# Sums of the attention values and the gate's differences move to PSUM, with a new order of the slots

### What is the reference?

```python
x = windowed_attention_and_3x3_conv(x)       # two window attentions, fused 1x1 conv, 3x3 conv, batch norm, relu
t = tokens(x); t = t + gelu(ln(t) @ fc1.T) @ fc2.T          # an MLP on 256 tokens of each image
# causal attention with rotary positions, 16 heads of 16, sequences of 256 tokens
t = t + attention(ln(t), w_qkv, w_out)
# eight experts, the best two of each token
logits = x_flat @ gate_w.T
weights, indices = jax.lax.top_k(logits, 2)
weights = jax.nn.softmax(weights, axis=-1)
combine = zeros((T, 8)).at[arange(T)[:, None], indices].add(weights)
for e in range(8):
    out = out + combine[:, e:e + 1] * (x_flat @ expert_w[e].T)
```

### What does the change do?

In `weigh`, VectorE writes the sum of the products' two parts back into PSUM, over the low parts, where it wrote it to the SBUF tile `mid`; the product with the reciprocals then reads PSUM and one SBUF tile. TensorE waits for that last product before it writes the bank anew, where it waited for the sum. In `gate_logits`, the scores stay in PSUM beside their SBUF copy, and one subtraction of all pairs, written to PSUM, takes the place of the two comparisons; `is_equal` and `is_gt` against zero come in the two operations that followed them. They lie in the bank of the experts with odd numbers, so expert 1 waits for step 4 of the gate and not for step 1. The lists of slots are new, and so are the numbers that place the first slots of the attention among those of the MLP; the attention's list now has `moe_statistics` and `moe_normalise` at its end with lag 0, and `qkv_normalise` a slot earlier (lag -4).

```diff
--- before.py
+++ after.py
@@ -157,19 +157,19 @@
 MLP, QKV, MOE = range(3)
 IN_MLP = 4
 MLP_SLOT = [
-    ("mlp_normalise", 3), ("mlp_base", 5), ("tokens", 2), ("load", 1), ("mlp_channels", 3), ("statistics", 6),
-    ("widen", 4), ("mlp_low", 3), ("narrow", 5)]
-FILL_FROM, FILL_SLOT, FILL_END = 6.75, 2.0, 62.5
+    ("load", 0), ("mlp_channels", 2), ("statistics", 5), ("widen", 3), ("mlp_low", 2), ("mlp_base", 1),
+    ("mlp_normalise", 1), ("narrow", 4), ("tokens", 0)]
+FILL_FROM, FILL_SLOT, FILL_END = 4.75, 1.8, 158.0
 IMAGE_SLOT = [
-    ("qkv_normalise", -3), ("moe_statistics", 1), ("maxima", -1, 1), ("values", -2), ("moe_normalise", 1),
-    ("attend", 0, 0), ("maxima", -1, 2), ("norm_channels", 1), ("split", 0, 0), ("attend", 0, 1), ("split", 0,
-    1), ("logits", 1), ("store", 1), ("expert", 1, 0), ("qkv_channels", -3), ("qkv_low", -3), ("attend", 0, 2),
-    ("maxima", -1, 3), ("split", 0, 2), ("expert", 1, 1), ("attend", 0, 3), ("expert", 1, 2), ("weigh", 0, 0),
-    ("split", 0, 3), ("maxima", -1, 4), ("attend", 0, 4), ("rotate", -3, 0), ("expert", 1, 3), ("weigh", 0, 1),
-    ("split", 0, 4), ("attend", 0, 5), ("maxima", -1, 5), ("expert", 1, 4), ("expert", 1, 5), ("weigh", 0, 2),
-    ("split", 0, 5), ("rotate", -3, 1), ("expert", 1, 6), ("weigh", 0, 3), ("expert", 1, 7), ("out_channels",
-    0), ("shifts", -1), ("shift_rows", -1), ("stack", -3), ("out_split", 0), ("rotated_low", -3), ("maxima", -2,
-    0), ("out_project", 0)]
+    ("maxima", -1, 2), ("attend", 0, 0), ("norm_channels", 1), ("split", 0, 0), ("attend", 0, 1), ("logits", 1),
+    ("qkv_channels", -3), ("split", 0, 1), ("expert", 1, 0), ("attend", 0, 2), ("split", 0, 2), ("qkv_low", -3),
+    ("maxima", -1, 3), ("expert", 1, 1), ("attend", 0, 3), ("weigh", 0, 0), ("expert", 1, 2), ("split", 0, 3),
+    ("maxima", -1, 4), ("attend", 0, 4), ("weigh", 0, 1), ("split", 0, 4), ("expert", 1, 3), ("attend", 0, 5),
+    ("rotate", -3, 0), ("store", 1), ("split", 0, 5), ("expert", 1, 4), ("weigh", 0, 2), ("maxima", -1, 5),
+    ("expert", 1, 5), ("expert", 1, 6), ("weigh", 0, 3), ("expert", 1, 7), ("out_channels", 0), ("shifts", -1),
+    ("shift_rows", -1), ("out_split", 0), ("rotate", -3, 1), ("maxima", -2, 0), ("qkv_normalise", -4), ("stack",
+    -3), ("out_project", 0), ("moe_statistics", 0), ("rotated_low", -3), ("maxima", -2, 1), ("values", -3),
+    ("moe_normalise", 0)]
 
 
 def image_order():
@@ -1168,7 +1168,7 @@
 
                 n = c * GROUPS + gr
                 pe.wait_ge(e2_lo, c * NU + LONG[gr] + 1)
-                freed(pe, recip2, n)
+                freed(pe, o2_done, n)
                 long, short = E_BUFFER[LONG[gr]], E_BUFFER[gr // 2 * 3]
                 for t in range(TILES):
                     for h in range(GH):
@@ -1206,7 +1206,7 @@
 
             def expert(c, e):
                 if e == 1:
-                    pe.wait_ge(gate_step, c * 9 + 1)
+                    pe.wait_ge(gate_step, c * 9 + 4)
                 elif e > 1:
                     pe.wait_ge(acc_done, (c * EXPERTS + e - 1) * 2)
                 token_product(back_bank(e), MOE, "wexp", e * 2 * C, C).then_inc(expert_done, 1)
@@ -1475,14 +1475,15 @@
                 dve.wait_ge(pv2, n + 1)
                 pv = bank(1, 1)[:, 0:2 * GH * D2].rearrange("p (t h d) -> p t h d", t=TILES, h=GH)
                 sums = rs[:].rearrange("p (t h) -> p t h", t=TILES)
-                nc.vector.reciprocal(sums, pv[:, :, :, L1D])
-                nc.vector.tensor_copy(mid[:], pv[:, :, :, D1:D2]).then_inc(mid2, 1)
+                nc.vector.tensor_copy(mid[:], pv[:, :, :, D1:D2])
+                nc.vector.reciprocal(sums, pv[:, :, :, L1D]).then_inc(mid2, 1)
                 dve.wait_ge(mid2, n + 1)
-                nc.vector.tensor_tensor(mid[:], pv[:, :, :, 0:L1D], mid[:], ALU.add).then_inc(recip2, 1)
+                nc.vector.tensor_tensor(pv[:, :, :, D1:D2], pv[:, :, :, 0:L1D], mid[:], ALU.add).then_inc(recip2, 1)
                 dve.wait_ge(recip2, n + 1)
                 nc.vector.tensor_tensor(
                     o2[:, :, gr * GH * L1D:(gr + 1) * GH * L1D].rearrange("p t (h d) -> p t h d", h=GH),
-                    mid[:], sums.unsqueeze(3).to_broadcast([P, TILES, GH, L1D]), ALU.mult).then_inc(o2_done, 1)
+                    pv[:, :, :, D1:D2], sums.unsqueeze(3).to_broadcast([P, TILES, GH, L1D]),
+                    ALU.mult).then_inc(o2_done, 1)
 
             def out_split(c):
                 low_part(c, MOE, back_bank(0), o2_hi, o2_lo)
@@ -1503,22 +1504,24 @@
                     dve.wait_ge(gate_step, c * 9 + n)
 
                 grid = [P, TILES, EXPERTS, EXPERTS]
-                of, against = lg[:].unsqueeze(3).to_broadcast(grid), lg[:].unsqueeze(2).to_broadcast(grid)
+                scores = back_bank(1)[:, 0:TILES * EXPERTS].rearrange("p (t e) -> p t e", t=TILES)
+                beyond = (back_bank(1)[:, TILES * EXPERTS:TILES * EXPERTS * (EXPERTS + 1)]
+                          .rearrange("p (t e j) -> p t e j", t=TILES, e=EXPERTS))
+                of, against = lg[:].unsqueeze(3).to_broadcast(grid), scores.unsqueeze(2).to_broadcast(grid)
                 pairs = lambda t: t[:].rearrange("p t (e j) -> p t e j", e=EXPERTS)
-                before = const("before").unsqueeze(1).to_broadcast([P, TILES, EXPERTS * EXPERTS])
+                before = (const("before").rearrange("p (e j) -> p e j", e=EXPERTS).unsqueeze(1)
+                          .to_broadcast(grid))
                 freed(dve, acc_done, c * EXPERTS * 2)
                 dve.wait_ge(logits, c + 1)
-                step(nc.vector.tensor_copy(lg[:], back_bank(1)[:, 0:TILES * EXPERTS]
-                                           .rearrange("p (t e) -> p t e", t=TILES)), 1)
-
-                nc.vector.tensor_reduce(g1[:, 0:TILES], lg[:], op=ALU.max, axis=AX)
-                nc.vector.tensor_tensor(pairs(cmp), against, of, ALU.is_gt)
-                step(nc.vector.tensor_tensor(pairs(eq), against, of, ALU.is_equal), 2)
-
-                nc.vector.tensor_tensor(gate[:], lg[:], g1[:, 0:TILES].unsqueeze(2).to_broadcast([P, TILES, EXPERTS]),
+                step(nc.vector.tensor_copy(lg[:], scores), 1)
+
+                nc.vector.tensor_reduce(g1[:, 0:TILES], scores, op=ALU.max, axis=AX)
+                step(nc.vector.tensor_tensor(beyond, against, of, ALU.subtract), 2)
+
+                nc.vector.tensor_tensor(gate[:], scores, g1[:, 0:TILES].unsqueeze(2).to_broadcast([P, TILES, EXPERTS]),
                                         ALU.subtract).then_inc(gate_max, 1)
-                step(nc.vector.tensor_tensor(eq[:], eq[:], before, ALU.mult), 3)
-                step(nc.vector.tensor_tensor(cmp[:], cmp[:], eq[:], ALU.add), 4)
+                step(nc.vector.scalar_tensor_tensor(pairs(eq), beyond, 0.0, before, ALU.is_equal, ALU.mult), 3)
+                step(nc.vector.scalar_tensor_tensor(pairs(cmp), beyond, 0.0, pairs(eq), ALU.is_gt, ALU.add), 4)
                 step(nc.vector.tensor_reduce(rank[:], pairs(cmp), op=ALU.add, axis=AX), 5)
                 dve.wait_ge(gate_exp, c + 1)
                 step(nc.vector.scalar_tensor_tensor(gate[:], rank[:], 2.0, gate[:], ALU.is_lt, ALU.mult), 6)
```

### What did one profiled run look like?

One profiled execution on the slowest core, in us unless ns is written; L12 is line 12 of the kernel. 1 busy time (PEld: TensorE's weight loads), 2 busy tenths in 40 slices (PEclk: granted clock), 3 DMA queues, 4 the chain that ended last, 5 costly groups with the idle time before them and its releaser, 6 DMA issues.

```text
span 732.1 us, 19600 instructions
## 1 busy us (share of the span) xinstructions
PE 595.4 (81%) x8352; PEld 482.7 (66%) x8352; DVE 508.5 (69%) x1053; ACT 349.6 (48%) x581; POOL 254.3 (35%) x274
## 2 busy tenths in 40 slices
PE   5838999999999899683797876696969787968667
PEld 4637787888878787562586755484848475746455
DVE  2577677686868678503365667798979798978665
ACT  4444365563636363204797528454444444443530
POOL 1010203032121303002497757364545454534430
PEclk9878999999999999886699988799989998989697
DMA  8204001010110000001012210211111111100000
GB/s 291 80 2 129 17 2 55 3 55 3 55 41 30 2 2 3 1 1 29 30 32 73 59 46 20 56 34 57 40 51 34 57 34 57 45 17 17 1 17 15
DMA packets 18696, 29.19 MB, mean 40 GB/s; under 512 B 2824, under 2 KB 11528, under 8 KB 18608
## 3 DMA queue, kind: packets, MB, share of 16 engines
q1 hardware_dynamic: 18608, 27.93, 12.3%
HBM read 21.49 MB, written 6.42 MB: 38 GB/s over the span
## 4 chain that ended last, share of the span: by engine, by line
DVE 21%; PE 18%; ACT 5%; issue 5%; POOL 4%; DVEq 0%; POOLq 0%; ACTq 0%
PE ps L202 13%; DVE acc L1539 4%; DVE mx L1447 3%; DVE eq L1516 2%; DVE cmp L1515 2%; PE ps L1118 1%; POOL rstd L1337 1%; PE ps L1036 1%; DVE st L1390 1%; ACT prob L1300 1%; DVE cl_moe L1401 1%; DVE turned L1434 1%; DVE mid L1481 1%; ACT tn_moe L1227 1%; DVE t L1494 1%
## 5 line engine op out<-in xcount | busy, mean ns | idle before, releaser
L1374 POOL TENSOR_TENSOR e2l<-prob,e2h 128x1024 f16<-128x1024 f32 x48 | 102.1, 2138 | 66.7 <-ACT e2h L1306 66.3
L202 PE MATMUL ps<-secondh,ch_moe 128*128 128x256 f16 (+1 forms) x320 | 88.8, 286 | 12.3 <-DVE cl_moe L1401 9.0
L202 PE MATMUL ps<-secondh,cl_moe 128*128 128x256 f16 (+1 forms) x320 | 89.7, 287 | 0.0
L202 PE MATMUL ps<-secondl,ch_moe 128*128 128x256 f16 (+1 forms) x320 | 89.7, 287 | 0.0
L515 PE MATMUL ps<-yh,wconvh 128*128 128x256 f16 x288 | 81.9, 284 | 4.6 <-POOL yl L674 4.6
L674 POOL TENSOR_TENSOR yl<-y,yh 128x128 f16<-128x128 f32 x32 | 13.1, 444 | 204.0 <-ACT yh L621 204.0
L515 PE MATMUL ps<-yh,wconvl 128*128 128x256 f16 x288 | 81.9, 284 | 0.0
L515 PE MATMUL ps<-yl,wconvh 128*128 128x256 f16 x288 | 81.5, 283 | 0.0
L1447 DVE TENSOR_REDUCE mx<-ps 128x4 f32<-128x1024 f32 (+1 forms) x48 | 58.3, 1214 | 5.2 <-PE ps L1127 5.0
L1300 ACT ACTIVATE prob<-ps 128x1024 f32<-128x1024 f32 x48 | 48.7, 1015 | 15.3 <-PE ps L1127 15.0
L1306 ACT ACTIVATE e2h<-prob 128x1024 f16<-128x1024 f32 x48 | 50.7, 1056 | 3.5
(11 more groups left out here) (215 smaller groups left out, 1891.8 us busy)
## 6 DMA issues: line engine op xcount, KB each, us to landing
weights_stage<-in_second SPq DMA_DIRECT2D x6, 684.0 KB, 4.1
qs<-rope_scratch SPq DMA_DIRECT2D x48, 64.0 KB, 2.3
ks<-rope_scratch SPq DMA_DIRECT2D x48, 64.0 KB, 2.3
weights_stage<-in_wconv SPq DMA_DIRECT2D x6, 384.0 KB, 4.5
xw<-in_xw SPq DMA_DIRECT2D x8, 256.0 KB, 2.8
xc<-in_xc SPq DMA_DIRECT2D x8, 256.0 KB, 2.7
rope_scratch<-rh SPq DMA_DIRECT2D x8, 256.0 KB, 2.3
rope_scratch<-rl SPq DMA_DIRECT2D x8, 256.0 KB, 2.6
```

The costliest lines, as they stand in the source:

```text
L202: last = nc.tensor.matmul(out_ap, lhs[x], rhs[w], start=done == 0, stop=done == n - 1)
L1374: nc.gpsimd.tensor_tensor(el[e][:], prob[u % 2][:], eh[e][:], ALU.subtract).then_inc(e2_lo, 1)
```

### What were the times without the change?

| what | value |
|---|---|
| time, median of 3 | 733.63 us (728.61 to 734.03) |
| the profiled execution | 733.99 us, span 732.1 us |
| busy, share of the span | PE 595.4 us (81%), DVE 508.5 us (69%), ACT 349.6 us (48%), POOL 254.3 us (35%) |
| chain that ended last, by engine | DVE 21%, PE 18%, ACT 5%, issue 5%, POOL 4% |
| of it by line | L202 (split products) 13%, L1539 (experts' sum) 4%, L1447 (maxima) 3%, L1516 (`is_equal`) 2%, L1515 (`is_gt`) 2% |

### What happened to the run time?

The edit saved 2.8% of the run time.

The changed kernel takes 709.38 us (706.03 to 710.23), the kernel before 732.24 us in the same comparison. The ratio is 0.9724, with a 95% interval of 0.9685 to 0.9763, so about 20 us, 2.8%, are gone. (The medians alone differ by 22.9 us.) A second comparison of the same two gave 0.9720 (0.9693 to 0.9746), and there the medians differ by 19.9 us.

What follows compares the result with a forecast made beforehand. It took VectorE and TensorE as both close to full, with TensorE's 26.7 us an image the bound after the change. Terms of 22 + 4 - 3 - 2 = 21 us off gave 712 us, between 699 and 725.

Steps and rivals of the forecast that it cites:

- That GpSimd causes the waits, and not the form of the operations: VectorE operations with two SBUF operands seem to wait for GpSimd's running operation; with one in PSUM, about 0.29 us each.
- The gate: Two comparisons become one subtraction: 3.2 us an image, 26 us in all, of which 22 counted as lying on the path.
- The divided values: Value products in the attention: (716 - 292) ns x 32 = 14 us, of which 4 counted, competing in VectorE's queue.
- The new order: New order of the slots where attention and experts run: counted as zero, give or take 6 us.
- A ceiling from TensorE: TensorE's 26.7 us an image then bound it; from 32 us only some 4 can be had: 3 off for eight images.
- The later release of expert 1 by step 4, with TensorE's wait for the divided values: TensorE's longer waits, about 1 us and 0.3 us, mostly covered by other products: 2 us back.
- The way to a slower end: New order makes TensorE idle 3 us more each image, ending near 742 us; slower by over 1% had chance 0.03.

### Why the prediction came out right

The forecast was 712 us, between 699 and 725, faster by over 1% with a chance of 0.90; the kernel took 709.38 us, ratio 0.9724. The direction, the mechanism and the total held. Several terms of the sum did not, and their errors cancelled: that the total came within 3 us is in part luck.

The main cause of the gain: VectorE's operations with both operands in SBUF waited until a running GpSimd operation that reads SBUF had ended: they took 0.7 to 2 us each on average for 0.29 us of work, and in the changed kernel the large ones no longer wait. With both moves to PSUM alone, in the old order of the slots, the kernel took 710.09 us, ratio 0.9761: 17.4 us, against about 20 with the new order too. VectorE's share of the chain that ended last fell from 21% to 10%.

- That GpSimd causes the waits, and not the form of the operations: right. With GpSimd's subtraction in four pieces and VectorE's code untouched, the comparisons fell from 1535 and 1968 ns to 288 and 699 ns and the kernel took 713.97 us; with memsets in its place, which read nothing and leave the low parts at zero, they took 282 and 284 ns beside a busy GpSimd. In the kernel before itself the first comparison took 281 ns in the last image, beside which GpSimd ran nothing. The Trainium skill, page "SBUF — State Buffer", section "SBUF: two separate sides", says that the two engines share a pair of ports under an exclusive lock, held for a whole instruction, and that a VectorE operation with two SBUF inputs competes only with a GpSimd operation that reads SBUF. The traces agree on both points: the ends of the waits fall within 0.2 us of the ends of GpSimd's instructions, and the comparisons did not wait for the memsets.
- The gate was counted with 22 of its 26 us. It was the largest term and too large: with the gate's move alone the kernel lost 8.0 us (ratio 0.9890). The step that failed was that the wait goes with the operation. It went on to the next one with two SBUF operands: the product with the ranks, on 16 elements, rose from 175 to 1878 ns and ended with GpSimd's second subtraction, 13.6 us in all for eight images. In the changed kernel it is the gate's last product that inherits a wait, in three images of eight, 5.4 us in all.
- The divided values were counted with 4 of 14 us, as work beside the path. With that move alone the kernel lost 9.8 us (ratio 0.9866). The step that failed was to take them as beside the path. TensorE waited 9.0 us in all for the last of them before it transposed them for the output product, and with that move alone 2.8 us. The rest is not pinned down. VectorE was busy for 199.3 of the 240.8 us of seven images, 83%; that time saved in so full a queue shows in the end, wherever in the queue it lies, is my reading and no run tests it.
- The new order was counted as zero, give or take 6 us. Alone it took off 11.7 us (716.28 us, ratio 0.9839), most likely because it starts the gate beside one of GpSimd's subtractions and not two: the second comparison fell from 1968 to 280 ns with its code unchanged. On top of the two moves it adds about 3 us, which can't be told from nothing (0.9761 and 0.9720, with intervals that overlap). The waits that it takes away are largely the same ones. The new order also comes with a higher granted clock of TensorE: 0.910 to 0.919 in six executions with the order alone, 0.901 to 0.913 in eleven of the kernel before. What that is worth was not separated. It isn't the main cause: with the two moves in the old order the clock was 0.899 to 0.910, and 17.4 us were gone.
- A ceiling from TensorE was counted with 3 us, from 26.7 us of work in an image of 32 us. The 32 us were the length of a window and not of an image: from gate to gate an image took 34.4 us on average before and 31.8 after, with TensorE busy for 27.4 and 26.2 of them, so TensorE was busy for about four fifths and not full. Still the runs suggest a limit near 2.8%: with GpSimd's subtraction nearly left out the old kernel came to 0.9716, with every wait of the gate taken away (and expert 1 released later) it came to 0.9767 in the old order and 0.9745 in the new, and in these kernels the chain has TensorE with 29 to 33% and VectorE with 7 or 8%. The limit isn't sharp: the one execution with memsets took 705.42 us, less than any with the subtraction nearly left out (707.92 us and more). If it is TensorE, then by its chain of products, evictions and releases, not as a full engine. What exactly ends that chain was not isolated.
- The later release of expert 1 by step 4, with TensorE's wait for the divided values, was counted with 2 us. It wasn't measured alone. TensorE sat idle for 2.8 us in all before products with the values until divided values were ready, where it had no such wait before. A release five steps later still, and nothing else, took the ratio from 0.9720 to 0.9802, 6 us, so it is a tight place.
- The way to a slower end, by an order that leaves TensorE idle, did not come: an image takes 31.8 us, where it took 34.4.

Nothing that was tried beat the changed kernel clearly. Moving the ranks and sums of the gate to PSUM took away its last wait (844 to 170 ns on average) and ended at 709.92 us, because expert 1 then gets its bank later: with the later release alone the kernel took 713.50 us. Cutting GpSimd's operation in four on top of the change ended at 714.58 us. There GpSimd's time for it rose by 20% and TensorE waited 6.9 us for the low parts, where it had waited 1.7 us; that this is the whole loss is not shown.

### What carries over to other kernels?

Look in the groups by line for small VectorE operations whose mean is several times that of others of the same size, and ask in the timeline whether they end together with a GpSimd instruction. Look at the shortest and the longest too: a mean of 844 ns was five operations of 0.17 us and three of nearly 2 us. If they do end together, put one operand in PSUM, shift the order of the queue, or cut GpSimd's instruction. Before counting such a wait as saved, find the next operation with two SBUF operands in the same queue, since it inherits the wait if the other engine is still running. Measure an image from a mark to the same mark in the next, and not by a window of round bounds, before you call an engine full. Two remedies for the same wait do not add, and the buffer that a remedy occupies has a release of its own that may cost as much as the wait.

### What did the runs show of the hardware?

- A wait of this kind does not depend on the size of the waiting operation: one on 16 elements per partition took up to 2.13 us, with 0.17 us of work.
- Two SBUF operands are not the only case. A conversion that reads one SBUF tile (128x32, float32 to float16) took 2.33 us once and 0.18 us in the other seven images. In that one case it ended at 430.95 us, and GpSimd's addition of the rotated parts, 2.34 us long, at 430.91 us. Its eight executions in the kernel before, shortest, median and longest in ns:

```profile
L1457 DVE TENSOR_SCALAR mx2h<-mx x8: 180/181/2332, 428.6 to 673.5; 128x32 f16<-128x32 f32 x8
```

- GpSimd lost hardly anything by it. In the kernel before, the seven subtractions that began while a comparison was still waiting took 2172 to 2179 ns, 0.04 us more than the median of 2132 ns; after the change none took more than 2146 ns.
- GpSimd's subtraction of 128x1024 elements takes 2.13 us, and a piece of 128x256 took 0.68 us on average where 0.53 us would be a quarter. Cutting it shortens the waits and lengthens the engine's own work by a fifth.
- A memset of 128x1024 takes GpSimd 952 ns, in float32 and in float16 alike, and VectorE's comparisons of 128x128 with two SBUF operands beside it took 0.28 to 0.29 us, as without GpSimd.
